# A graph layer on one core: gather indices copied ahead of the finish work, products of k with normalised rows, and ranges without assertions

**Profile.** How to read it: one execution, slowest core, us unless ns; L and a number is a source line. 1 busy time by engine, 2 the same in 40 slices (tenths; PEclk the granted TensorE clock), 3 DMA queues, 4 the chain that set the end, 5 groups by cost and what they waited for, 6 DMA issues and landing times. The chain is left out here.

```text
span 3443.9 us, 70400 instructions
## 1 busy us (share of the span) xinstructions
PE 2823.8 (82%) x12906; PEld 1562.3 (45%) x12907; DVE 2122.2 (62%) x5521; ACT 1469.0 (43%) x3850; POOL 1772.1 (51%) x1847
## 2 busy tenths in 40 slices
PE   4979989999993777777777788888888864888886
PEld 4945556666662222222233333333333333665664
DVE  4557798877776334444545555555565555777776
ACT  2545521111110444444444545555555532555554
POOL 1245511122231666666655566555566635777776
PEclk9999999999996889999999999999999975999998
DMA  4235500111111555656655566666666664566665
GB/s 165 85 132 164 164 25 24 37 43 46 52 52 44 153 164 169 177 171 180 179 171 180 175 192 189 188 190 195 197 194 191 190 213 133 102 108 107 111 109 82
DMA packets 203017, 468.47 MB, mean 136 GB/s; under 512 B 43201, under 2 KB 55860, under 8 KB 201687
## 3 DMA queue, kind: packets, MB, share of 16 engines
q0 software_dynamic: 100592, 320.33, 35.2%
q1 hardware_dynamic: 102375, 147.59, 13.3%
HBM read 387.27 MB, written 80.43 MB: 136 GB/s over the span
## 5 line engine op out<-in xcount | busy, mean ns | idle before, releaser
L939 POOL DMA_INDIRECT rows<-h_rows,idx x954 | 967.3, 1014 | 700.1 <-issue 288.6
L1052 PE MATMUL acc_ps<-rows,W 128*128 128x512 f32 x1908 | 1046.9, 657 | 326.8 <-DMA rows<-h_rows,idx 189.3
L1052 PEld LDWEIGHTS acc_ps<-rows,W 128*128 128x128 f32 x1908 | 321.7, 199 | 994.5 <-issue 766.1
L977 ACT ACTIVATE e_pos<-pqb,es_col 128x128 f32<-128x128 f32 x954 | 373.2, 391 | 239.4 <-issue 193.8
L1149 DVE TENSOR_TENSOR e_top<-e_pos,e_neg 128x384 f32<-128x384 f32 x318 | 173.5, 557 | 371.5 <-ACT e_neg L978 191.9
L978 ACT ACTIVATE e_neg<-pqb,es_col 128x128 f32<-128x128 f32 x954 | 368.7, 386 | 23.1 <-issue 22.6
L1155 DVE SCALAR_TENSOR_TENSOR W<-window,dst_col,e_top 128x128 f32<-128x128 f32 x954 | 279.3, 347 | 153.0 <-issue 76.9
L972 ACT COPY idx<-src_col 128x2 int32 x477 | 80.1, 186 | 548.8 <-SPq L921 277.6
L699 DVE TENSOR_SCALAR masked<-p_window,dst_col,hi_col 128x128 f32<-128x128 f32 x954 | 281.6, 365 | 43.6 <-DVE p_window L691 41.4
L676 POOL MEMSET top<- 128x768 f32 x48 | 35.4, 738 | 471.8 <-DVE folded L707 471.8
L1572 PE MATMUL hid_ps<-xsT,w_now 128*128 128x128 f32 x1680 | 215.8, 282 | 69.3 <-issue 61.9
(11 more groups left out here) (258 smaller groups left out, 4350.5 us busy)
## 6 DMA issues: line engine op xcount, KB each, us to landing
lo_row<-src_lo SPq DMA_DIRECT2D x102, 256.0 KB, 3.2
rows<-h_rows,idx POOLq DMA_INDIRECT x954
xb<-in_x SPq DMA_DIRECT2D x49, 256.0 KB, 2.6
h_rows<-hb SPq DMA_DIRECT2D x49, 256.0 KB, 2.1
fold_w<-in_x SPq DMA_DIRECT2D x49, 256.0 KB, 2.5
res_rows<-fold_w SPq DMA_DIRECT2D x49, 256.0 KB, 2.0
a_own<-h_rows SPq DMA_DIRECT2D x49, 256.0 KB
a_xr<-res_rows SPq DMA_DIRECT2D x49, 256.0 KB
```

The source lines that it names most:

```text
L939: nc.gpsimd.indirect_dma_start(G[j][:], None, h_rows, bass.IndirectOffsetOnAxis(ap=idx[:, j:j + 1], axis=0)).then_inc(row_in[j], 16)
L977: nc.scalar.activation(e_pos[:, half, j, :], pqb[s][:, 0, :], ACT.Exp, bias=es_col[:, ds(at_tile + (half * HT + j), 1)])
L1052: nc.tensor.matmul(acc_ps[s][:], W[:, j, :], G[j][:], start=(opens and j == 0), stop=(j == VT - 1), skip_group_check=True).then_inc(row_us ...
```

**Starting point.**

| | us |
|---|---|
| Median of three runs | 3438.95 (3436.69 to 3449.57) |
| Profiled execution: time, span | 3445.63, 3443.9 |
| Busy in the span: TensorE, VectorE | 2823.8 (82%), 2122.2 (62%) |
| Busy in the span: GpSimd, ScalarE | 1772.1 (51%), 1469.0 (43%) |
| Gathers of rows (GpSimd, 954) busy | 967.3 |
| First and last index copy of the gather stage | 1126.0, 2784.4 |

**Task.**

```python
xn = _layernorm(x)
# graph attention
h = xn @ W.T
e = leaky_relu((h @ a_src)[src] + (h @ a_dst)[dst], 0.2)
e = exp(e - segment_max(e, dst)[dst])
alpha = e / segment_sum(e, dst)[dst]
gnn = xn + elu(segment_sum(alpha[:, None] * h[src], dst) + bias)
# linear attention, 8 heads of 64
q, k, v = relu(xn @ Wq.T), relu(xn @ Wk.T), xn @ Wv.T
ksum = k.sum(nodes)
attn = einsum('bhnd,bhne->bhde', k, v) * temperature
mix = (einsum('bhnd,bhde->bhne', q, attn) / clip(q . ksum, 100)) @ Wproj.T + bproj
x = x + gnn + mix
x = x + experts(_layernorm(x))
```

**Patch.** Four parts. The layer norm stage also stores the normalised rows to `xn_rows`; the attention stage reads them back, GpSimd adds them to the residual directly, and TensorE multiplies them with k (`n_ps`) in place of computing v, kv and ks. GpSimd sums k, and at the end of the stage Wv is applied once and the fold follows in the same block. VectorE's first visit of a node tile writes its masks straight into `top`, which is now one buffer and needs no clearing. In the gather stage ScalarE copies the first indices of the next node tile around the finish work instead of between the first exponentials. The bounds of a node tile come packed in two words, as visit numbers, and their assertions and those of the expert numbers are gone.

```diff
 # layer norm stage
+                                if back4:
+                                    t, s, i = back4
+                                    sp.wait_ge(xn_ready, t + 1 + XR)
+                                    sp.dma_start(xn_rows[ds(t * P, P), :], xn[s][:]).then_inc(xn_out[s], 16)
...
+                                    dve.wait_ge(xn_out[s], 16 * i + 16)
                                     nc.vector.tensor_scalar(xn[s][:], xb[s][:], mv[s][:, 0:1], sd[s][:, 1:2],
                                                             ALU.subtract, ALU.mult).then_inc(xn_ready, 1)
-                                    nc.vector.tensor_scalar(ln_keep[:, ds(t, 1), 0], sd[s][:, 1:2], 1.0, None, ALU.add)
-                                    nc.vector.scalar_tensor_tensor(ln_keep[:, ds(t, 1), 1], mv[s][:, 0:1], -1.0, sd[s][:, 1:2],
-                                                                   ALU.mult, ALU.mult).then_inc(ln_kept, 1)
 # ranges
-                return [(nc.s_assert_within(found[4 * k], 0, ET - 2 * VT), nc.s_assert_within(found[4 * k + 1], VT + 1, ET - VT + 1),
-                         nc.s_assert_within(found[4 * k + 2], -ET, NT * ET)) for k in range(n)]
+                out, visits_to = [], eng.snap(found[1] & 0xFFFF)
+                for k in range(n):
+                    first = nc.s_assert_within(eng.snap(found[2 * k] & ((1 << AT_BITS) - 1)), 0, ET - 2 * VT,
+                                               skip_runtime_bounds_check_because="the setup stage takes the minimum with ET - 2 * VT")
+                    stop = eng.snap((visits_to + (found[2 * k] >> AT_BITS)) & 0xFFFF)
+                    out.append((first, visits_to, stop))
+                    visits_to = stop
+                return out
 # attention stage, GpSimd
-                            nc.gpsimd.tensor_copy(ln_now[:], ln_keep[:, ds(t, 1), :].rearrange("p o k -> p (o k)")).then_inc(rest_step, 1)
-                            hold(pool, rest_step, 3 * t + 2)
-                            nc.gpsimd.tensor_scalar(rest[s][:], rest[s][:], ln_now[:, 0:1], ln_now[:, 1:2], ALU.mult, ALU.add).then_inc(rest_step, 1)
+                            nc.gpsimd.tensor_tensor(rest[s][:], rest[s][:], normed[s][:], ALU.add).then_inc(rest_step, 1)
...
-                            if not isinstance(t, int):
-                                hold(pool, fold_step, 3 * t + 1)
-                                nc.gpsimd.memset(top[s][:], 0.0).then_inc(top_clear, 1)
+                            nc.gpsimd.tensor_tensor(k_sum[:], k_sum[:], kb[s][:], ALU.add).then_inc(ks_added, 1)
 # attention stage, VectorE
-                            hold(dve, top_clear, t + 1)
-                            with dve.Fori(first, limit, VT) as at_tile:
-                                v = dve.snap((((at_tile + shift) & 0xFFFF) * VISIT) >> 16)
+                            for h in (0, 1):
+                                for j in range(h * HT, h * HT + HT):
+                                    put = nc.vector.tensor_scalar(top[:, j, :], window[:], dst_col[:, ds(first + j, 1)], hi_col[:, ds(first + j, 1)],
+                                                                   ALU.is_equal, ALU.mult)
+                                put.then_inc(topped, 1)
+                            dve.sem_inc(half_ready, 2)
+                            tile_at = tile_of(dve, first, start)
+                            with dve.Fori(start + 1, stop) as v:
+                                at_tile = tile_at(v)
 # attention stage, TensorE
-                                last = nc.tensor.matmul(v_ps[:], xnT[s][:, c, :], wqkv[:, c, 2 * D:3 * D], start=(c == 0), stop=(c == KC - 1))
-                            last.then_inc(v_done, 1)
...
-                                nc.tensor.matmul(kv_ps[:, cs], vb[s][:, cs], kb[s][:, cs], start=False, stop=False, skip_group_check=True)
-                                last = nc.tensor.matmul(ks_ps[:, c:c + 1], kb[s][:, cs], C["ones"], start=False, stop=False, skip_group_check=True)
+                                last = nc.tensor.matmul(n_ps[c][:], normed[s][:, c * P:(c + 1) * P], kb[s][:], start=False, stop=False, skip_group_check=True)
+                            last.then_inc(n_done, 1)
...
+                        pe.wait_ge(n_copied, KC)
+                        for c in range(KC):
+                            cs = slice(c * P, (c + 1) * P)
+                            for k in range(KC):
+                                last = nc.tensor.matmul(k_ps[:, cs], wqkv[:, k, 2 * D + c * P:2 * D + (c + 1) * P], by_dim[:, k, cs],
+                                                        start=(k == 0), stop=(k == KC - 1))
                             last.then_inc(kv_done, 1)
 # gather stage, ScalarE
-                            with act.Fori(first, limit, VT) as at_tile:
-                                v = visit_no(act, at_tile, shift)
...
+                            exponents(0, start, first, s)
+                            exponents(1, start, first, s)
...
+                                first_next, visit_next = range_of.first_behind(t), stop
+                            with act.Fori(start + 1, stop) as v:
+                                at_tile = tile_at(v)
+                                exponents(0, v, at_tile, s)
+                                indices(0, v, at_tile)
+                                exponents(1, v, at_tile, s)
+                                indices(1, v, at_tile)
+                                indices(2, v, at_tile)
+                            if more:
+                                indices(0, visit_next, first_next)
                             if not isinstance(t, int) or t < NT - 2:
                                 widened(t + 2, s)
...
                             nc.scalar.copy(xfT[:], T_ps[:]).then_inc(xfT_ready, 1)
+                        if now and more:
+                            indices(1, visit_next, first_next)
                         if back4:
...
                             nc.scalar.activation(xf[s][:], x2[s][:], ACT.Identity, bias=nm[s][:], scale=sd[s][:, 1:2]).then_inc(xf_ready, 1)
+                        if now and more:
+                            indices(2, visit_next, first_next)
                         if back2:
 # experts
-                            return nc.s_assert_within(one & (NE - 1), 0, NE - 1)
+                            return nc.s_assert_within(one & (NE - 1), 0, NE - 1, skip_runtime_bounds_check_because="the mask leaves nothing else")
```

More of the change, by code:

```diff
@@ L60 @@
 assert LC % 2 == 0 and NT <= LC and LT * NT <= D
-VISIT = 65536 // VT + 1
+AT_BITS = 10
+assert ET <= 1 << AT_BITS and ET // VT << AT_BITS < 1 << 24
 def const_layout():
@@ L188, in gps_layer @@
         fold_w = sb(graph, "fold_w", [P, KC, D])
-        ranges = sb(graph, "ranges", [1, NT * 4], I32)
+        ranges = sb(graph, "ranges", [1, NT * 2], I32)
         w_self = sb(graph, "w_self", [P, NT])
@@ L345, in _ @@
                             sp.sem_inc(xn_ready, XR)
-                            for t, s, i in tiles(sp, NT, XR):
-                                sp.wait_ge(xn_ready, t + 1)
-                                sp.dma_start(xb[s][:], a["x"][ds(t * P, P), :]).then_inc(x_in[s], 16)
+                            for s in range(XR):
+                                sp.sem_inc(xn_out[s], 16)
+                            for now, _, _, _, back4 in lagged(sp, NT, XR, 1, XR):
+                                if now:
+                                    t, s, i = now
+                                    sp.wait_ge(xn_ready, t + 1)
+                                    sp.dma_start(xb[s][:], a["x"][ds(t * P, P), :]).then_inc(x_in[s], 16)
+                                if back4:
+                                    t, s, i = back4
+                                    sp.wait_ge(xn_ready, t + 1 + XR)
+                                    sp.dma_start(xn_rows[ds(t * P, P), :], xn[s][:]).then_inc(xn_out[s], 16)
+                            for s in range(XR):
+                                sp.wait_ge(xn_out[s], 16 * (len(range(s, NT, XR)) + 1))
                         @block.gpsimd
@@ L589, in load_ranges @@
             def load_ranges(eng, t, n):
-                _, found = nc.values_load_multi_w_load_instructions(ranges[:, ds(4 * t, 4 * n - 1)], [eng.engine], min_val=-ET, max_val=NT * ET,
-                                                                    skip_runtime_bounds_check_because="each one that is used is asserted below")
-                return [(nc.s_assert_within(found[4 * k], 0, ET - 2 * VT), nc.s_assert_within(found[4 * k + 1], VT + 1, ET - VT + 1),
-                         nc.s_assert_within(found[4 * k + 2], -ET, NT * ET)) for k in range(n)]
+                _, found = nc.values_load_multi_w_load_instructions(ranges[:, ds(2 * t, n + 1)], [eng.engine], min_val=0, max_val=max(ET // VT + 1 << AT_BITS, NT * ET),
```

(141 more changed lines are left out.)

110 lines of the change are left out of this document (40 added, 70 removed).

**Forecast.** VectorE was taken to bound the attention stage, TensorE and the gathers alternately the gather stage. 3439 - 95 (attention) - 86 (gather) - 5 (experts and layer norm) = 3253 us, 8 in 10 between 3175 and 3340.

**After the run.** Change in run time: +0.55%.

The changed kernel takes 3461.11 us (median of 14 runs, 3447.27 to 3486.18) against 3443.26 us for the kernel before (14 runs): ratio 1.0055, 95% interval 1.0039 to 1.0072. It is slower by half a per cent where 3253 us was forecast. The profiled execution spans 3464.5 us, 20.6 us more than before.

The account below looks back on a forecast made before the run.

Parts of the forecast that it names:

- three gains: Whole kernel: 95 us from the attention stage, 86 from the gather stage, 5 from expert stage and layer norm together.
- What shortens the stage is VectorE's side: Attention stage: VectorE, not TensorE, ends it, so less VectorE work and a fold moved under it save about 95 us.
- 54 for maxima: Attention stage: first visits write masks straight into top, so two maxima of 550 ns go per node tile, 49 x 1.1.
- 34 for range arithmetic: Attention stage, issue before p_window: ranges without assertions halve 1.4 us a tile, 0.7 x 49 = 34 us.
- 13 for the folding: End of attention stage: the fold moves under VectorE's work; its wait for wproj was 7.5 us, with the products 13.
- I take 1.8 us a boundary, 86 us: Gather stage, between node tiles: indices copied ahead send gathers about 3 us sooner, TensorE's boundary work fills most; 48 x 1.8.
- the counter-path: Gather stage boundaries: ScalarE's wait for landings delays x2 and next weights; 4 us each, 192 us, about 3536 us; slower 0.04.
- 5 us less for the layer norm and the experts together: Expert stage and layer norm: less VectorE work but 12.8 MB more of stores, put at 5 us together.

**Why the forecast was wrong.**

The forecast was 3253 us from three gains; the kernel measured 3461.11 us against 3443.26, slower by 0.55%. **The main cause of the measured outcome is two waits that the sum held at nothing: in the attention stage GpSimd's additions hold VectorE up by 131.2 us, of which about 22 us were there before, and in the gather stage ScalarE's index copies, moved ahead of its finish work, cost 57.6 us (some 8 us less by two other runs with that order).** With the additions left out alone the kernel took 3343.7 us; with ScalarE's old order put back alone it took 3411.32 us (the kernel before took 3449.38 us beside these runs). The two were not taken away together.

- *"What shortens the stage is VectorE's side", about 95 us in the attention stage.* The terms that were listed (54 for maxima, 34 for range arithmetic, 13 for the folding) add up to 101 and not to 95; the slip is small against the miss. The step was right about which engine ends the stage: TensorE's last product of the loop moved from about 1045 to 958 us and its wait for VectorE grew from 40.3 to 123.1 us, with nothing won. The listed terms also came, nearly as sized: the maxima gave 162.0 - 117.4 = 44.6 us (54 forecast), the range arithmetic 66.8 - 28.3 = 38.5 us (34), the folding under VectorE's work 14.1 us (13). What failed is a term that the sum did not hold. The diff gave GpSimd two additions in place of one scaling, one small copy and one clearing per node tile, and I priced its work at nothing because GpSimd was idle most of the stage. VectorE's masks went from 281.6 to 371.1 us and its folds and windows from 70.9 to 90.2 us: 109 us. Less 44.6 us of maxima and 54.1 us of idle time, that makes +10 us; the stage's last maximum came 9.0 us later. With all three additions left out it came 131.2 us earlier.
- The trace of before could have told: there, too, a mask beside GpSimd's addition lasted up to 1293 ns against a median of 341.

```profile
L699 DVE TENSOR_SCALAR masked<-p_window,dst_col,hi_col x954: 328/341/1293, 447.0 to 1083.3; 128x128 f32<-128x128 f32 x191
```

But it was one addition a tile, behind a clearing that waited for VectorE's fold, so about half of it fell into VectorE's own idle time at the start of a tile: VectorE was busy during 48% of that addition's time before, and during 92 to 97% of each of the three after. The change cut the tie: the additions now come when k is ready, wherever VectorE is. The Trainium skill, in "SBUF — State Buffer", section "Who interferes with whom", says that VectorE and GpSimd share a pair of ports as an exclusive lock, taken among others by a VectorE instruction with two SBUF inputs against a GpSimd instruction that reads SBUF, and that the loser blocks for the whole instruction. The trace agrees: a 292 ns maximum took 1.25 us beside an addition of 1.42 us, and in turn an addition that met VectorE's maxima took 2.32 us. Most of the loss, though, fell on the masks, which read one SBUF tensor and two scalars per partition; the runs show that additions hold them up too (472 ns in the mean, 344 without additions), but not by which of the ports' rules.
- *"I take 1.8 us a boundary, 86 us" in the gather stage, from indices copied ahead.* The gathers did go out sooner, and TensorE's wait for rows fell from 189.3 to 99.6 us. The step that failed is that nothing else would move: I named the counter-path (ScalarE waits for landings, VectorE's last step of the output row, x2, waits for ScalarE and stands ahead of the next weights), priced it at 4 us a boundary and gave slower 4% in all. It is what happened, at 57.6 / 48 = 1.2 us a boundary: VectorE's idle time before x2 rose from 9.9 to 260.4 us and TensorE's wait for weights from 39.3 to 139.6 us. A copy may only follow the landing of the rows that the old indices fetched, so each copy ahead is a wait, and ScalarE works in order.
- The gain itself was also too large. With ScalarE's ELU work in front of the copies the kernel took 3400.2 us, only 0.5% under the old order: once the weights were in time, TensorE waited for rows again (148.4 us), and what GpSimd waited less for indices (306 to 231 us) it waited more for TensorE to use the single row buffers (67 to 142 us). The 33.6 us that this stage did win under the old order are another term that the sum did not hold. They come from the rest of the change, the simpler bounds or the split first visit; which of them was not separated.
- *5 us less for the layer norm and the experts together.* Not seen: the layer norm and lookups end where they did, and from the last index copy to the end it is 1.7 us more.

**What to carry to other kernels.**

Work on an engine that is idle is not free when it shares something with the engine that ends the stage: price each GpSimd addition by what VectorE's instructions take beside one, and look in the trace for the longest of a group, not its median. In an engine that works in order, an instruction moved forward takes its wait with it; before moving a copy ahead of finish work, ask what the copy waits for and who waits for the finish work. When a wait falls by half and the span does not move, look for the wait that took its place on the same engine (rows 189.3 to 99.6, weights 39.3 to 139.6).

**What the runs showed of the hardware.**

The loss by GpSimd's additions was close to linear: VectorE ended 44.6 us earlier with 49 additions taken away and 131.2 us earlier with 147, 0.91 and 0.89 us each, of additions that last about 1.3 us. A few longer gaps of TensorE cost more than the same idle time in short ones: its idle time before the gather stage's accumulating products was 326.8 us before the change and 328.5 us after, but gaps of over 2 us made up 77.7 us of it before and 146.6 us after, and the products themselves took 1046.9 and 1065.3 us. Behind one such gap of 3.25 us the granted clock was 0.50 (1.2 GHz), where it had been 1.00 before it.
